# Splitting every tile of an adjacency product, and loading expert weights slot by slot

## What was changed

All eight chunks are split, in a ring of sixteen units with eight parts kept. Block 0's sixteen units are all loaded at the start, the last nine behind the small loads. Expert weights are no longer kept on chip: each slot's weights (514 KB) are loaded into one of four buffers, the first after the blocks, a later one once the sum of four slots before is done. The normalising of blocks 0 to 5 moves from VectorE to ScalarE, with a scale and a shift; VectorE makes the negated mean and GpSimd the shift. Row work and support copy come a chunk or more later, and the matmuls that build the routing tables come after tiles 20 and 22 of block 0, not 21 and 25.

```diff
-PART = 4
+PART = 8
-SPLIT = CHUNKS - 1
-HALVES = SPLIT * SUBS
-RING = HALVES // 2
+HALVES = CHUNKS * SUBS
+SPLIT_TILES = HALVES * SK
+RING = HALVES
+FIRST_UNITS = 7
-ACT_SUPPORT_AT, ACT_SQUARES_AT, ACT_RELU_SQUARES_AT, ACT_FINAL_AT, ACT_TANH_AT = 1, 2, 3, 4, 6
+ACT_SUPPORT_AT, ACT_SQUARES_AT, ACT_NORMALISE_AT, ACT_RELU_SQUARES_AT, ACT_FINAL_AT, ACT_TANH_AT = 2, 3, 3, 4, 5, 7
-DVE_NORMALISE_AT, DVE_MAX_AT, DVE_GAINS_AT, DVE_X2_AT = 2, 4, 5, 6
-PE_ROWS_AT, PE_TURN_AT = 0, 2
-SLOTS_AT, TABLES_AT = 21, 25
+DVE_MAX_AT, DVE_GAINS_AT, DVE_X2_AT = 5, 6, 7
+PE_ROWS_AT, PE_TURN_AT = 0, 4
+SLOTS_AT, TABLES_AT = 20, 22
...
             def load_block(b, par):
+                if isinstance(b, int) and b == 0:
+                    return
                 for h in range(HALVES):
+                    if isinstance(b, int) and b == 1:
+                        sp.wait_ge(first_used, h + 1)
                     else:
-                        sp.wait_ge(lo_made, (b - 1) * HALVES + h - RING + 1)
+                        sp.wait_ge(lo_made, (b - 2) * HALVES + h + 1)
...
+            def load_slot(s, n):
+                value = registers(mybir.EngineType.SP, dve_rows, s, 1, EXPERTS)[0]
+                wait(sp, w_summed, s - 3)
+                sp.dma_start(f_r[n][:, :], wr_t[bass.ds(value, 1), :, :].rearrange("a p n -> (a p) n")).then_inc(wr_loaded[n], 16)
+            sp.wait_ge(meta_ready, 1)
             sp.wait_ge(half_used, (BLOCKS - 1) * HALVES)
+            for s in range(8):
+                load_slot(s, s % 4)
             sp.wait_ge(x2_stored, (BLOCKS - 2) * 16)
...
+                pool.wait_ge(rstd_ready, b + 1)
+                nc.gpsimd.tensor_tensor(shift_b[:, :, :], neg_b[:, :, :], rstd_b[:, :, :], ALU.mult).then_inc(shift_ready, 1)
...
+            def normalise(b, par):
+                act.wait_ge(shift_ready, b + 1)
+                wait(act, ln_turned, b)
+                for q in range(TILES):
+                    ins = nc.scalar.activation(ln_out[:, q * D:(q + 1) * D], xr[:, par, q, :], ACT.Identity,
+                                               bias=shift_b[:, q, :], scale=rstd_b[:, q, :])
+                ins.then_inc(ln_ready, 1)
...
+                    V.tensor_scalar(neg_b[:, :, 0], mv_b[:, :, 0], -1.0, None, ALU.mult)
                     V.tensor_scalar(var_b[:, :, 0], mv_b[:, :, 1], LN_EPS, None, ALU.add).then_inc(var_ready, 1)
...
-            def expert_weights(e, q):
-                weight_sum(e, q, slice(0, LAYERS * KH)).then_inc(w_summed, 1)
+            def expert_weights(slot, q):
+                dve.wait_ge(wr_loaded[q], (slot - q) * 4 + 16)
+                V.tensor_tensor(f_w[q][:, :], f_r[q][:, :], ws[:, :, :].rearrange("p k n -> p (k n)"), ALU.add).then_inc(w_summed, 1)
```

More of the change, by code:

```diff
@@ L41 @@
 SUBS = 2
-PART = 4
+PART = 8
 SW = CW // SUBS
 SK = CK // SUBS
-SPLIT = CHUNKS - 1
-HALVES = SPLIT * SUBS
-RING = HALVES // 2
+HALVES = CHUNKS * SUBS
+SPLIT_TILES = HALVES * SK
+SPLIT_QUADS = (SPLIT_TILES + 3) // 4
+RING = HALVES
+FIRST_UNITS = 7
 LAYERS, EXPERTS = 2, 16
@@ L116, in build @@
         xm = sb("xm", [P, KT, D])
-        raw = sb("raw", [P, RING * SW + CW])
-        weff = sb("weff", [P, LAYERS * KH, E1, HB])
+        raw = sb("raw", [P, RING * SW])
         ws = sb("ws", [P, LAYERS * KH, HB])
@@ L146, in build @@
         rstd_b = sb("rstd_b", [P, TILES, 1])
+        neg_b = sb("neg_b", [P, TILES, 1])
+        shift_b = sb("shift_b", [P, TILES, 1])
         later = rl[0:GROUPS, 0:GROUPS]
@@ L182, in build @@
             adj_hi = sb_split("adj_hi", [P, PART, SW])
-            xt_hi = sb_split("xt_hi", [P, SPLIT * CK, D])
-            xt_lo = sb_split("xt_lo", [P, SPLIT * CK, D])
+            xt_hi = sb_split("xt_hi", [P, SPLIT_TILES, D])
+            xt_lo = sb_split("xt_lo", [P, SPLIT_TILES, D])
         h0 = sb("h0", [P, KH, N])
+        f_r = [sb(f"f_r{n}", [P, LAYERS * KH * HB]) for n in range(4)]
         f_w = [sb(f"f_w{n}", [P, LAYERS * KH * HB]) for n in range(4)]
@@ L214, in build @@
         route_loaded = sem("route_loaded")
-        wr_loaded = [sem(f"wr_loaded{lk}") for lk in range(LAYERS * KH)]
+        wr_loaded = [sem(f"wr_loaded{n}") for n in range(4)]
         pool_step = sem("pool_step")
@@ L241, in build @@
         unit_loaded = [sem(f"unit_loaded{n}") for n in range(RING)]
-        last_loaded = sem("last_loaded")
         hi_made = sem("hi_made")
@@ L246, in build @@
         first_used = sem("first_used")
-        native_used = sem("native_used")
         support_copied = sem("support_copied")
@@ L263, in build @@
         rstd_ready = sem("rstd_ready")
+        shift_ready = sem("shift_ready")
         ln_ready = sem("ln_ready")
@@ L329, in build, with halves_of, quad_of, unit_full @@
         unit = [raw[:, r * SW:(r + 1) * SW] for r in range(RING)]
-        last = raw[:, RING * SW:RING * SW + CW]
+        def halves_of(c):
+            return [h for h in range(c * SUBS, (c + 1) * SUBS) if h < HALVES]
+        def quad_of(g):
+            return slice(4 * g, min(4 * g + 4, SPLIT_TILES))
         def part_of(par, half):
             return ((1 - par) * (HALVES % PART) + half) % PART
-        def unit_full(b, half):
-            return (2 * b + half // RING + 1) * 16
+        def unit_full(b):
+            return b * 16 + 16
         def h0_at(n):
@@ L379, in _, with load_first @@
             sp.dma_start(b_bc[:, :], bias.rearrange("(a n) -> a n", a=1).to_broadcast([P, D])).then_inc(b_loaded, 16)
-            for r in range(RING):
+            def load_first(r):
                 sp.dma_start(unit[r], adj_t[0, :, r * SW:(r + 1) * SW]).then_inc(unit_loaded[r], 16)
+            for r in range(FIRST_UNITS):
+                load_first(r)
             sp.dma_start(r_int[:, 0:GROUPS], route.rearrange("(a n) -> a n", a=1).to_broadcast([GROUPS, GROUPS])).then_inc(route_loaded, 16)
@@ L388, in _ @@
             sp.dma_start(ws[:, :, :], ws_t).then_inc(wload, 16)
[L390 to L395, removed]
+            for r in range(FIRST_UNITS, RING):
+                load_first(r)
             def load_block(b, par):
+                if isinstance(b, int) and b == 0:
+                    return
@@ L398, in load_block @@
                 for h in range(HALVES):
[L399 to L403, removed]
-                    else:
-                        sp.wait_ge(lo_made, (b - 1) * HALVES + h - RING + 1)
-                    sp.dma_start(unit[h % RING], adj_t[bass.ds(b, 1), :, h * SW:(h + 1) * SW].rearrange("a p n -> (a p) n")
-                                 ).then_inc(unit_loaded[h % RING], 16)
@@ L408, in load_block @@
[L408 to L411, removed]
-            blocks(sp, load_block)
-            for lk in range(1, LAYERS * KH):
-                load_experts(lk)
+                    if isinstance(b, int) and b == 1:
+                        sp.wait_ge(first_used, h + 1)
+                    else:
+                        sp.wait_ge(lo_made, (b - 2) * HALVES + h + 1)
@@ new lines, in load_block @@
+                    sp.dma_start(unit[h], adj_t[bass.ds(b, 1), :, h * SW:(h + 1) * SW].rearrange("a p n -> (a p) n")
+                                 ).then_inc(unit_loaded[h], 16)
+            blocks(sp, load_block)
+            def load_slot(s, n):
+                value = registers(mybir.EngineType.SP, dve_rows, s, 1, EXPERTS)[0]
+                wait(sp, w_summed, s - 3)
+                sp.dma_start(f_r[n][:, :], wr_t[bass.ds(value, 1), :, :].rearrange("a p n -> (a p) n")).then_inc(wr_loaded[n], 16)
@@ L420, in _ @@
             sp.dma_start(x2.rearrange("p (b n) -> p b n", n=ROWS), x2_dram.rearrange("b p n -> p b n")).then_inc(x2_loaded, 16)
+            with sp.Fori(2, SLOTS // 4) as quad:
+                for n in range(4):
+                    load_slot(quad * 4 + n, n)
             for n, (tile, count) in enumerate(OUTPUTS):
@@ L449, in _ @@
                                     pattern=[[-1, GROUPS]], channel_multiplier=1).then_inc(consts_made, 1)
-            nc.gpsimd.memset(weff[:, :, EXPERTS, :], 0.0).then_inc(ws_made, 1)
             pool.wait_ge(x_loaded[3], 16)
@@ L569, in split_hi @@
             def split_hi(b, par, c):
-                for h in range(c * SUBS, (c + 1) * SUBS):
-                    act.wait_ge(unit_loaded[h % RING], unit_full(b, h))
+                for h in halves_of(c):
+                    act.wait_ge(unit_loaded[h], unit_full(b))
                     wait(act, half_used, (b - 1) * HALVES + h - PART + 1)
-                    nc.scalar.activation(adj_hi[:, part_of(par, h), :], unit[h % RING], ACT.Copy).then_inc(hi_made, 1)
+                    nc.scalar.activation(adj_hi[:, part_of(par, h), :], unit[h], ACT.Copy).then_inc(hi_made, 1)
             def hi_quad(g):
-                act.wait_ge(xt_sum, 4 * g + 4)
-                nc.scalar.activation(xt_hi[:, 4 * g:4 * g + 4, :], xm[:, 4 * g:4 * g + 4, :], ACT.Copy).then_inc(xt_hi_made, 1)
+                act.wait_ge(xt_sum, quad_of(g).stop)
```

(57 more changed lines are left out.)

## The computation

```python
# x 4096x128, adj 4096x4096, 16 experts with two layers of 256x256, 64 groups of 64 tokens
def _L0_gnn_ref(x, adj, weight, bias):
    h = proj(mobius_matvec(weight, x, C_IN), C_IN)
    h = proj(mobius_add(h, hyp_bias, C_IN), C_IN)
    x_tangent = logmap0(h, C_IN)
    support_t = adj @ x_tangent                    # 4096x4096 @ 4096x128
    h = proj(expmap0(support_t, C_IN), C_IN)
    xt = relu(logmap0(h, C_IN))
    return proj(expmap0(xt, C_OUT), C_OUT)

def _L0_ffn_ref(x, route_id, Wi, bi, Wr, br, Ws, bs, Wo, bo):
    h = relu(flat @ Wi.T + bi)
    for l in range(n_layers):
        shared = h @ Ws[l].T + bs[l]
        routed = sum(where(route == e, h @ Wr[l, e].T + br[l, e], 0) for e in range(16))
        h = relu(shared + routed + h)
    return h @ Wo.T + bo

x = x + _L0_gnn_ref(layernorm(x), adj, ...)
x = x + _L0_ffn_ref(layernorm(x), route_id, ...)
```

## Where the time went without the edit

| what | value |
|---|---|
| time, median of 3 runs | 337.79 us (337.06 to 337.89) |
| the profiled execution: time, span | 337.88 us, 336.4 us |
| busy: TensorE, VectorE, ScalarE, GpSimd | 320.3, 284.4, 229.4, 94.4 us |
| DMA share and rate, 90 to 215 us | 0.98 to 1.01, 372 to 390 GB/s |
| one slot of the expert stage | about 1.75 us |

### One profiled run, no edit

The page is one execution under the profiler, slowest core; times in us unless marked ns, Lnnn a source line. Parts: engine busy times, 40 slices in busy tenths (PEclk is TensorE's granted clock), DMA queues, the critical chain, the costliest instruction groups (busy, mean ns, idle before and its releaser), DMA issues.

```text
span 336.4 us, 6704 instructions
## 1 busy us (share of the span) xinstructions
PE 320.3 (95%) x1749; PEld 254.3 (76%) x1749; DVE 284.4 (85%) x778; ACT 229.4 (68%) x561; POOL 94.4 (28%) x130
## 2 busy tenths in 40 slices
PE   6967999899999999999999999999999999999895
PEld 6955434586786886886886877864599999999795
DVE  3998987979989889899899898875869999999366
ACT  1697795498695875976976976916767777777500
POOL 3000000022832031032031222311188666665000
PEclk9999999999999999999999999999999999999999
DMA  6999988699999999999999999996050000000024
GB/s 198 368 410 417 350 317 267 203 381 411 338 399 383 355 361 399 385 392 340 391 407 355 394 385 358 405 428 262 0 190 1 2 0 0 0 0 0 1 95 156
DMA packets 23541, 88.32 MB, mean 263 GB/s; under 512 B 3040, under 2 KB 3936, under 8 KB 21984
## 3 DMA queue, kind: packets, MB, share of 16 engines
q1 hardware_dynamic: 22400, 84.41, 66.4%
q0 software_dynamic: 1120, 3.67, 2.8%
HBM read 84.40 MB, written 3.67 MB: 262 GB/s over the span
## 4 chain that ended last, share of the span: by engine, by line
PE 84%; DVE 7%; ACT 5%; issue 1%; POOL 1%; DVEq 0%; POOLq 0%; ACTq 0%
PE banks L1306 12%; PE banks L1308 12%; PE banks L1307 12%; PE banks L1364 11%; PE banks L1372 10%; PE banks L1281 7%; PE banks L1290 7%; PE banks L1334 4%; PE banks L1403 4%; PE banks L1220 2%; DVE adj_lo L995 1%; ACT sq L520 1%; ACT adj_hi L573 1%; PE banks L1266 1%; DVE sc L694 1%
## 5 line engine op out<-in xcount | busy, mean ns | idle before, releaser
L995 DVE TENSOR_TENSOR adj_lo<-raw,adj_hi 128x1024 fp32r<-128x1024 f32 x98 | 116.6, 1227 | 11.8 <-ACT adj_hi L573 8.9
L573 ACT ACTIVATE adj_hi<-raw 128x1024 fp32r<-128x1024 f32 x98 | 102.5, 1068 | 24.0 <-PE banks L1308 14.7
L1306 PE MATMUL banks<-adj_hi,xt_hi 128*128 128x512 f32 x196 | 80.9, 413 | 1.9 <-DVE adj_lo L995 1.9
L1308 PE MATMUL banks<-adj_hi,xt_lo 128*128 128x512 f32 x196 | 76.7, 391 | 0.0
L1307 PE MATMUL banks<-adj_lo,xt_hi 128*128 128x512 f32 x196 | 76.5, 390 | 0.0
L1121 DVE TENSOR_TENSOR f_w<-weff,ws 128x1028 f32<-128x1028 f32 (+1 forms) x41 | 49.6, 1211 | 5.8 <-POOL f_h L501 2.6
L501 POOL COPY f_h<-h 128x128 f32 x80 | 46.6, 614 | 24.1 <-PE banks L1364 17.7
L1306 PEld LDWEIGHTS banks<-adj_hi,xt_hi 128*128 128x128 f32 x196 | 36.8, 188 | 13.0 <-issue 4.6
L1307 PEld LDWEIGHTS banks<-adj_lo,xt_hi 128*128 128x128 f32 x196 | 36.9, 188 | 8.3 <-issue 1.4
L1308 PEld LDWEIGHTS banks<-adj_hi,xt_lo 128*128 128x128 f32 x196 | 36.8, 188 | 8.2
L1364 PE MATMUL banks<-f_h,f_w 128*128 128x128 f32 x320 | 42.2, 275 | 0.3 <-issue 0.3
(11 more groups left out here) (210 smaller groups left out, 371.0 us busy)
## 6 DMA issues: line engine op xcount, KB each, us to landing
raw<-adj_t SPq DMA_DIRECT2D x112, 512.0 KB, 5.8
weff<-wr_t SPq DMA_DIRECT2D x4, 2056.0 KB, 16.3
raw<-adj_t SPq DMA_DIRECT2D x8, 1024.0 KB, 7.3
xm<-x SPq DMA_DIRECT2D x4, 512.0 KB, 6.5
xt_in<-x_t SPq DMA_DIRECT2D x4, 512.0 KB, 8.2
xr<-x_rows POOLq DMA_DIRECT2D x8, 256.0 KB, 4.9
x_dram<-xr POOLq DMA_DIRECT2D x6, 256.0 KB, 4.1
xm<-x_dram SPq DMA_DIRECT2D x1, 1536.0 KB, 6.6
```

The lines of the kernel that those rows point to most:

```text
L573: nc.scalar.activation(adj_hi[:, part_of(par, h), :], unit[h % RING], ACT.Copy).then_inc(hi_made, 1)
L995: V.tensor_tensor(adj_lo[:, at, :], unit[h % RING], adj_hi[:, at, :].bitcast(F32), ALU.subtract).then_inc(lo_made, 1)
L1306: T.matmul(bank[par][:, :], xt_hi[:, t, :], hi, start=(t == 0), stop=False)
L1308: mm = T.matmul(bank[par][:, :], xt_lo[:, t, :], hi, start=False, stop=False)
```

## A guess before measuring

VectorE was to become the blocks' bound: 11.2 us net work against 10.7 us slack, about 0.5 us later, offset by splitting about 1.5 us sooner and slightly shorter ScalarE waits; 1.4 us saved, 336.4 us, range 332.8 to 339.6.

## Measured

The edit cost 6.9% of the run time.

The changed kernel takes 361.44 us (median of 4 runs, 358.77 to 361.74) against 337.72 us before: 1.069 times, 95% interval 1.065 to 1.074. The profiled execution took 361.35 us, its span is 359.7 us, 23.3 us more than before. The mean granted clock of TensorE is 0.98, where it was 1.00.

The account below looks back on a forecast made before the run.

Parts of the forecast that it names:

- TensorE would need 22.9 us a block, 4.8 us less over seven: Block stage: twelve split matmuls, 2.75 us, replace the last chunk's 3.43 us, so TensorE alone needs 4.8 us less.
- VectorE becomes the bound and uses up the gain: Block stage: net 11.2 us more VectorE work against 10.7 us slack, so its last row work starts about 0.5 us later.
- The fourteen additional subtractions: Block stage, VectorE: making the additional low parts takes fourteen more subtractions at 1.19 us, 16.7 us in all.
- the 336.4 us that the sum gave: Whole kernel: the terms together save 1.4 us, giving a forecast time of 336.4 us.
- VectorE's 8.9 us of waits for ScalarE are slack that the new work can fill, and eight parts let the others run ahead: Block stage: these waits count in VectorE's 10.7 us of slack; eight parts only let other engines run ahead of it.
- VectorE begins to split about 1.5 us sooner: Start of the blocks: earlier table matmuls should let VectorE begin splitting about 1.5 us sooner.
- The expert stage stays as it is; a load has 5.8 us and an emptier queue: Expert stage: no change; with four buffers a load has 5.8 us, what a 512 KB load took with the queue full.
- The forecast's way to a slower kernel, 0.1 us in each slot: Expert stage: loads land 0.1 us late in each of 40 slots, one way to 340 us; chance of slower 0.27.
- The tail may lose the cover of the unsplit chunk: End of blocks: row work, no longer covered by 3.43 us of unsplit matmuls, delays the tail, 340 us; slower 0.27.

## Looking back

### Why the prediction was wrong

The main cause of the slowdown, 361.44 us instead of 337.72, is a wait in ScalarE's program order. The change moved TensorE's transposes of the normalised rows from the end of chunk 2 to that of chunk 4, and ScalarE's copy of them from the end of chunk 4 to that of chunk 5. ScalarE runs ahead of TensorE, comes to the copy with four units of the block not yet split, and stands there for about 3.3 us in each of six blocks, 19.8 us in all. VectorE, then TensorE run dry. With the transposes put back to chunk 2 and nothing else, the kernel took 340.61 us instead of 361.44; with the transposes left and the copy moved behind the last splits, 340.29 us. One late load in the expert stage cost about 4 us more.

The Trainium skill, page "TensorE: Matmul & The Clock Gate", section "Architectural detail: the array is 16× 32×32, not 1× 128×128", says that ScalarE's and VectorE's queues are strictly first in, first out. The trace agrees: the splits behind the copy started 0.5 us after it began, after its 3.26 us of idle time, and no split of the stage waited for a DMA.

Point by point:

- **TensorE would need 22.9 us a block, 4.8 us less over seven.** The size of its work was right: split matmuls are 0.228 us apart where nothing stops them. The gain never came: even with the transposes back at chunk 2 and the late load out of the way a block repeats every 23.7 us, against 23.59 before.
- **VectorE becomes the bound and uses up the gain.** The gain was used up, but by the chain of waits not by VectorE alone. The fourteen additional subtractions were forecast at 16.7 us and cost 130.7 - 116.6 = 14.1 us; all of VectorE's busy time rose by 7.3 us (284.4 to 291.7) and not by 11.2. With both edits together (transposes at chunk 2, residual load last) the kernel took 336.65 us, close to the 336.4 us that the sum gave, and that is in part luck: against 337.38 us before on that chip it saved 0.7 us and not 1.4, though VectorE had less to do and began sooner than forecast. In that kernel a block's chain of waits runs through TensorE's transposes after chunk 0, ScalarE's squares, which still wait 13.1 us for them, and GpSimd's powers, as well as through VectorE.
- **VectorE's 8.9 us of waits for ScalarE are slack that the new work can fill, and eight parts let the others run ahead.** This is the step that failed. The sum added up each engine's work and took its idle time as free to use. It did not follow where in its own program each engine now waits for another. The waits for ScalarE rose to 26.8 us. With eight parts and sixteen units ScalarE's splits themselves no longer stood idle (0.4 us in front of them, 24.0 before), but the room did not help an engine that was ahead and had a wait in its program before its next split.
- **VectorE begins to split about 1.5 us sooner.** It did, by 2.5 us: its first low part started at 57.92 us and not at 60.39.
- **The expert stage stays as it is; a load has 5.8 us and an emptier queue.** For 39 of 40 slots it was so: the loads took 4.5 us in the median, and VectorE never waited for them. But the 1.5 MB load of the residual was issued right in front of slot 8's weights, in the same queue, and those took 9.0 us. VectorE waited 4.1 us for them, and TensorE's next matmuls ran at the lower clock level (granted 0.53 from 280.58 to 284.18 us). With that load moved behind the last slot's weights alone, the kernel took 355.93 us, 5.5 us less, of which about 4.2 us are the expert stage's (95.1 us in the changed kernel, 90.9 with the load moved, 91.2 before). The forecast's way to a slower kernel, 0.1 us in each slot, was not the one that happened: it was one load, late once.
- **The tail may lose the cover of the unsplit chunk.** It did in the changed kernel: TensorE waited 1.4 us for VectorE's last normalising, and the handover is 1.6 us longer. With the transposes back at chunk 2 and the load last it is gone: from ScalarE's copy behind the last matmuls to the input product it is 2.2 us in that kernel, as before the change, and 3.8 in the changed one.

The Trainium skill, page "DMA: Bandwidth & Descriptors", section "Queues, rings and completion order", says that each DMA engine consumes the descriptors of a ring in ring order. The trace agrees: slot 8's weights, behind the 1.5 MB, took 9.0 us instead of 4.5.

The lower clock is a consequence, and the smaller part. With twelve matmuls added in TensorE's pause of each block from 2 on, the granted clock stayed at 1.00 through the blocks, and the time fell only by 3.3 us, to 358.1; the copy still waited 19.7 us. The changed kernel's own blocks agree: those at a granted clock of 1.00 repeat every 26.5 and 26.9 us, still about 3 us more than before, and those at 0.94 every 28.0 to 28.1. VectorE's later row work, moved one chunk earlier alone, left the time at 361.05 us: a block at 0.94 gained 0.9 us, but there every block ran at 0.94.

### What to carry to other kernels

Before adding up busy times, write down for each in-order engine what it does between the pieces of its main stream, and which engine makes what those operations wait for: an engine that runs ahead by design stops at the first such wait, and its lead is then only what it had finished. Put the consumer far enough behind the producer that the wait is over when the leading engine gets there, or behind the last piece of the stream. In a queue of small loads with a deadline, a large load without one belongs at the end.

### What the runs showed of the hardware

TensorE's clock fell to its lower level after some of the pauses in the blocks and not after others. In the changed kernel a pause of 2.51 us ended at 137.99 us, and the matmuls behind it were 0.43 us apart (granted clock 0.55 until 141.18 us). One of 2.10 us ended at 165.80 us and one of 2.45 us at 192.66 us, and the matmuls behind them were 0.23 us apart (granted clock 1.00 in the 3 us that followed). With the row work one chunk earlier the five longest pauses from 86 to 222 us were 2.07 to 2.10 us, and the clock fell in each of these blocks. So in these runs the length of the last pause alone does not tell whether the clock falls.

A block in which it fell took 1.1 to 1.9 us longer than one in which it did not: 28.0 to 28.1 against 26.5 and 26.9 us in the changed kernel, 28.4 against 26.5 us in the one with only the residual load moved. The mean granted clock was 0.98 in the changed kernel and 0.966 with the row work one chunk earlier, where TensorE waited less for low parts (14.7 and not 16.5 us). So two kernels with the same time can divide it differently between pauses and clock.
